# Bias by counts on VectorE, waits for single pieces, two quarters-first projections in the maxima banks, weights scaled on VectorE

### Which function is being tuned?

```python
def reference(x, src, dst, edge_attr_128, ...):
    x = x + gnn(_layernorm(x), [src, dst], edge_attr_128, ...)
    return x + ffn(_layernorm(x)[None], ...)[0]

def gnn(h, edge_index, edge_attr, ...):
    m = relu(concatenate([h[src], edge_attr], axis=1) @ W1.T + b1) @ W2.T + b2
    agg = segment_sum(m, dst)                # b2 arrives times the count of edges of a node
    gi, gh = agg @ W_ih.T + b_ih, h @ W_hh.T + b_hh
    i_r, i_z, i_n = split(gi, 3); h_r, h_z, h_n = split(gh, 3)
    r, z = sigmoid(i_r + h_r), sigmoid(i_z + h_z)
    n = tanh(i_n + r * h_n)
    h_new = (1 - z) * n + z * h
    return h + gamma * (h_new - run_mean) * rsqrt(run_var + 1e-5) + beta

def ffn(x, ...):
    idx_s, idx_t = argmax(route(mean(x))[:4]), argmax(route(mean(x))[4:])
    spatial = attention(layernorm_s(x), weights[idx_s])         # sq, sk, sv, then so
    temporal = xt + causal_attention(xt, weights[idx_t])        # tq, tk, tv, then to
    fused = cross_attention(spatial, temporal)                  # cq, ck, cv, then co
    x = x + fused
    return x + gelu(layernorm_mlp(x) @ mlp_w1.T + b1) @ mlp_w2.T + b2   # up0..up3, down
```

### What was edited?

The bias term of M leaves TensorE: the counts are kept on all 128 partitions and VectorE adds counts times bias to the bank, then ScalarE takes the high and VectorE the low. Gates r and z begin with the half that needs no M. "cq", the first key product of the cross block and "down" wait for single low pieces of their input in place of all. At the end of each attention block, the first three quarters (k = 0 to 2) of two sums of the projection are made in banks 5 and 6, one before the tail of the block and one behind it, and the last quarter follows when the last rows are split. The query weights of the chosen spatial expert are scaled by VectorE, and ScalarE writes the float32 value of the middle chunk's normed tiles, which VectorE did.

```diff
@@ -716,8 +712,9 @@
                             pool.wait_ge(t_mm, T_TILES[was][1])
                         else:
                             pool.wait_ge(agg_done, 1)
-                    pool.wait_ge(w_ld[n % 4], 16 * (n // 4 + 1))
-                    pool.tensor_scalar(raw, raw, scale, 1.0, ALU.mult, ALU.mult).then_inc(w_sc, 1)
+                    if name != "sq":
+                        pool.wait_ge(w_ld[n % 4], 16 * (n // 4 + 1))
+                        pool.tensor_scalar(raw, raw, scale, 1.0, ALU.mult, ALU.mult).then_inc(w_sc, 1)
 
                 def high():
                     pool.wait_ge(w_sc, n + 1)
...
@@ -813,7 +810,7 @@
 
         @block.tensor
         def _(pe):
-            def f_gemm(name, units, start_waits):
+            def f_gemm(name, units, start_waits, input_waits=None):
 
                 for s, v in start_waits:
                     pe.wait_ge(s, v)
@@ -826,9 +823,15 @@
                         todo = [(u, xp, s, r, k) for u, xp in units for k in range(KD)
                                 for s, r in ((0, 0), (0, 1), (1, 0))]
                         for m, (u, xp, s, r, k) in enumerate(todo):
+                            if input_waits and s == r == 0:
+                                for value in input_waits(u, k, c):
+                                    pe.wait_ge(f_lo, value)
                             mm = pe.matmul(bank[c][:, 0:w], slot(u)[:, s, k, bass.ds(i * 128, 128)],
                                            operand(xp, r, k, n0, w), start=(m == 0), stop=(m == len(todo) - 1))
                         mm.then_inc(f_mm, 1)
+
+            def low_of(name):
+                return lambda u, k, c: ([LOWS[name][0] + k * NC + c + 1 + NC] if k >= KD - 2 else [])
 
             def f_gemm_as_split(name, xp):
 
@@ -861,6 +864,8 @@
                         todo = [(x, u, k, s, r) for x, u in pairs for k in range(KD)
                                 for s, r in ((0, 0), (0, 1), (1, 0))]
                         for m, (x, u, k, s, r) in enumerate(todo):
+                            if u == "down3" and s == r == 0:
+                                pe.wait_ge(f_lo, LOWS["up3"][0] + (k + 1) * NC + NC)
                             mm = pe.matmul(bank[3 + b][0:P, :], x(s, k, bass.ds((2 * i + b) * P, P)),
                                            slot(u)[:, r, k, :], start=(m == 0), stop=(m == len(todo) - 1))
                         mm.then_inc(t_mm, 1)
...
@@ -959,18 +964,14 @@
                     pe.wait_ge(f_act, g0 + m + 1)
                     for k in range(KD):
                         for s, r in ((0, 0), (0, 1), (1, 0)):
-                            pe.matmul(bank[m % 3][:, 0:w], slot("w2")[:, s, k, i * 128:(i + 1) * 128],
-                                      split(4)[:, r, k, n0:n0 + w], start=(k == 0 and s == 0 and r == 0), stop=False)
-                    if m == 0:
-                        pe.wait_ge(c_s, 2)
-                    for s, r in ((0, 0), (0, 1), (1, 0)):
-                        mm = pe.matmul(bank[m % 3][:, 0:w], b2h[:, s, i * 128:(i + 1) * 128], cnth[:, r, n0:n0 + w],
-                                       start=False, stop=(s == 1))
+                            mm = pe.matmul(bank[m % 3][:, 0:w], slot("w2")[:, s, k, i * 128:(i + 1) * 128],
+                                      split(4)[:, r, k, n0:n0 + w], start=(k == 0 and s == 0 and r == 0),
+                                           stop=(k == KD - 1 and s == 1))
                     mm.then_inc(f_mm, 1)
 
-            for gate in "rz":
-                pe.wait_ge(w_split, SPLIT_AT["hh" + gate])
-                f_gemm(gate, [("ih" + gate, 6), ("hh" + gate, 3)], [(f_lo, f_split("M"))])
+            f_gemm("r", [("hhr", 3), ("ihr", 6)], [],
+                   lambda u, k, c: [LOWS["M"][0] + (c + 1) * KD + NC] if u == "ihr" and k == 0 else [])
+            f_gemm("z", [("hhz", 3), ("ihz", 6)], [])
 
             pe.wait_ge(w_split, SPLIT_AT["hhn"])
             g0 = F_TILES["n"][0]
...
@@ -1012,7 +1013,7 @@
                 elif x == KD:
                     pe.wait_ge(x_hi, KD)
                 elif x >= KD + 3:
-                    pe.wait_ge(x_lo, x - 2)
+                    pe.wait_ge(x_hi, x - 2)
                 for j in range(t_first, t_end):
                     mm = pe.transpose(bank[X_BANK[x]][:, (j - t_first) * P:(j - t_first + 1) * P], standard(j)[:, k, :],
                                       ident[0:P, 0:P])
...
@@ -1076,7 +1077,6 @@
                 if n == "s":
                     f_gemm_as_split("sq", x)
                 else:
-                    pe.wait_ge(f_lo, f_split({"t": "cq", "c": "to"}[n]))
                     pe.wait_ge(w_split, SPLIT_AT[n + "k" if n == "c" else n + "q"])
                 if n == "t":
                     f_gemm(n + "q", [(n + "q", x)], [])
@@ -1089,6 +1089,8 @@
                 n0, w = CH[c]
                 pe.wait_ge(f_act, F_TILES[name][0] + i * NC + c + 1)
                 for k in range(KD):
+                    if name == "ck" and i == 0 and k >= KD - 2:
+                        pe.wait_ge(f_lo, LOWS["to"][0] + k * NC + c + 1 + NC)
                     for s, r in ((0, 0), (0, 1), (1, 0)):
                         mm = pe.matmul(bank[c][:, 0:w], slot(name)[:, s, k, i * 128:(i + 1) * 128],
                                        operand(xp, r, k, n0, w), start=(k == 0 and s == 0 and r == 0),
...
@@ -1102,7 +1104,51 @@
                     for c in range(NC):
                         key_tile(name, xp, i, c)
 
-            def attention(a, x, source):
+            def first_quarters(name, xp, x, c):
+
+                n0, w = CH[c]
+                pe.wait_ge(w_split, SPLIT_AT[name])
+                pe.wait_ge(o_ev, x["p0"] + NC * (H // 2 - 1) + 1)
+                for k in range(KD - 1):
+                    for s, r in ((0, 0), (0, 1), (1, 0)):
+                        if name == "co":
+                            pe.matmul(bank[5 + c][0:P, :], split(xp)[:, s, k, c * P:(c + 1) * P], slot(name)[:, r, k, :],
+                                      start=(k == 0 and s == 0 and r == 0), stop=False)
+                        else:
+                            pe.matmul(bank[5 + c][:, 0:w], slot(name)[:, s, k, 0:128], split(xp)[:, r, k, n0:n0 + w],
+                                      start=(k == 0 and s == 0 and r == 0), stop=False)
+
+            def last_quarter(name, xp, c):
+
+                n0, w = CH[c]
+                for s, r in ((0, 0), (0, 1), (1, 0)):
+                    if name == "co":
+                        mm = pe.matmul(bank[5 + c][0:P, :], split(xp)[:, s, KD - 1, c * P:(c + 1) * P],
+                                       slot(name)[:, r, KD - 1, :], start=False, stop=(s == 1))
+                    else:
+                        mm = pe.matmul(bank[5 + c][:, 0:w], slot(name)[:, s, KD - 1, 0:128],
+                                       split(xp)[:, r, KD - 1, n0:n0 + w], start=False, stop=(s == 1))
+                mm.then_inc(t_mm if name == "co" else f_mm, 1)
+
+            def after_attention(a, name, xp):
+
+                for s, v in attention_over(a):
+                    pe.wait_ge(s, v)
+                for c in range(2):
+                    last_quarter(name, xp, c)
+                if name != "co":
+                    key_tile(name, xp, 0, 2)
+                    g0 = F_TILES[name][0]
+                    with pe.Fori(1, KD) as i:
+                        for c, (n0, w) in enumerate(CH):
+                            pe.wait_ge(f_act, g0 + i * NC + c + 1)
+                            todo = [(s, r, k) for k in range(KD) for s, r in ((0, 0), (0, 1), (1, 0))]
+                            for m, (s, r, k) in enumerate(todo):
+                                mm = pe.matmul(bank[c][:, 0:w], slot(name)[:, s, k, bass.ds(i * 128, 128)],
+                                               split(xp)[:, r, k, n0:n0 + w], start=(m == 0), stop=(m == len(todo) - 1))
+                            mm.then_inc(f_mm, 1)
+
+            def attention(a, x, source, name):
                 units, nu, nm = x["units"], len(x["units"]), len(x["maxima"])
                 firsts = {min(u for u in range(nu) if units[u][0] == c) for c in range(NC)}
 
@@ -1264,7 +1310,9 @@
                         pe.wait_ge(f_act, F_TILES[key][0] + (KD - 1) * NC + b + 1 + NC)
                     scores((0, 0, 0), u)
                 head_loop(head)
+                first_quarters(name, x["o"], x, 0)
                 tail(x, [(4, turn_rows)])
+                first_quarters(name, x["o"], x, 1)
 
             def attention_over(k):
 
...
@@ -1272,19 +1320,18 @@
 
 
             queries_keys(ATT[0], "xn")
-            attention(0, ATT[0], "xn")
-            f_gemm("so", [("so", 5)], attention_over(0) + [(w_split, SPLIT_AT["so"])])
-            f_gemm("cq", [("cq", 1)], [(f_lo, f_split("so")), (w_split, SPLIT_AT["cq"])])
+            attention(0, ATT[0], "xn", "so")
+            after_attention(0, "so", 5)
+            f_gemm("cq", [("cq", 1)], [], low_of("so"))
 
```

(123 more changed lines are left out.)

### Where does the old version spend its time?

One profiled execution on the slowest core, in us unless ns is written; L12 is line 12 of the kernel. 1 busy time (PEld: TensorE's weight loads), 2 busy tenths in 40 slices (PEclk: granted clock), 3 DMA queues, 4 the chain that ended last, 5 costly groups with the idle time before them and its releaser, 6 DMA issues.

```text
span 1897.8 us, 42002 instructions
## 1 busy us (share of the span) xinstructions
PE 1687.6 (89%) x14704; PEld 1111.6 (59%) x14704; DVE 1126.5 (59%) x1870; ACT 831.9 (44%) x1476; POOL 1038.9 (55%) x1100
## 2 busy tenths in 40 slices
PE   3699999989998798999998988888789999989998
PEld 2366666635556455666654556674456666644565
DVE  6556666641347666888842557773568888687200
ACT  2233333332114536666754346562156666554300
POOL 5666666562424705888882027773258888596000
PEclk9799999989998799999999999998899999999999
DMA  4466666711002411212221013323212122221000
GB/s 117 137 174 178 175 177 176 175 45 28 22 1 99 137 48 30 56 35 50 51 61 35 21 35 72 67 56 126 60 29 56 38 48 56 88 85 39 5 22 27
DMA packets 81722, 139.31 MB, mean 73 GB/s; under 512 B 31387, under 2 KB 38845, under 8 KB 80676
## 3 DMA queue, kind: packets, MB, share of 16 engines
q1 hardware_dynamic: 41330, 80.76, 16.7%
q0 software_dynamic: 35840, 41.15, 8.3%
q10 hardware_dynamic: 4384, 15.11, 2.2%
HBM read 93.16 MB, written 12.80 MB: 56 GB/s over the span
## 4 chain that ended last, share of the span: by engine, by line
PE 68%; DVE 17%; DMA 5%; issue 4%; ACT 4%; SPq 1%; POOL 1%; DVEq 0%; ACTq 0%; POOLq 0%
PE twin L829 13%; PE twin L1153 8%; DVE mxs L2049 6%; PE twin L914 6%; PE twin L1181 6%; PE twin L864 6%; PE twin L1121 5%; PE twin L1093 4%; PE twin L920 4%; PE twin L937 3%; PE twin L1246 3%; DMA pages<-pages 3%; PE twin L990 2%; DVE pages L2041 2%; PE twin L962 2%
## 5 line engine op out<-in xcount | busy, mean ns | idle before, releaser
L2049 DVE TENSOR_REDUCE mxs<-twin 125x1 f32<-125x500 f32 (+2 forms) x544 | 328.8, 640 | 95.2 <-PE twin L1121 94.4
L1153 PE MATMUL twin<-pages 128*125 128x500 f16 (+7 forms) x1312 | 317.9, 340 | 41.7 <-DVE pages L2041 35.5
L829 PE MATMUL twin<-pages,slots 128*128 128x500 f16 (+1 forms) x1584 | 292.9, 348 | 17.6 <-DVE pages L1710 4.9
L769 POOL TENSOR_TENSOR pages<-scratch,pages 125x500 f16<-125x500 f32 (+1 forms) x237 | 265.2, 1125 | 18.0 <-ACT pages L1551 3.4
L740 POOL DMA_INDIRECT pages<-proj_d,turns x160 | 198.8, 1243 | 108.7 <-PE twin L920 56.9
L829 PEld LDWEIGHTS twin<-pages,slots 128*128 x1584 | 157.1, 99 | 153.3 <-issue 35.3
L767 POOL CAST pages<-scratch 125x500 f16<-125x500 f32 x181 | 108.4, 599 | 247.3 <-ACT scratch L1546 246.9
L1121 PE MATMUL twin<-pages 128*125 128x500 f16 (+3 forms) x624 | 179.2, 347 | 35.9 <-DVE mxs L2049 18.0
L1710 DVE TENSOR_TENSOR pages<-scratch,pages 128x500 f16<-128x500 f32 (+3 forms) x120 | 86.9, 728 | 156.6 <-ACT pages L1357 152.7
L1416 ACT ACTIVATE pages<-twin 125x1024 f16<-125x1024 f32 x80 | 81.9, 1023 | 202.1 <-PE twin L920 202.1
L1153 PEld LDWEIGHTS twin<-pages 128*125 128x125 f16 (+1 forms) x1312 | 130.6, 136 | 55.2 <-issue 31.2
(11 more groups left out here) (232 smaller groups left out, 2826.4 us busy)
## 6 DMA issues: line engine op xcount, KB each, us to landing
pages<-pages SPq DMA_DIRECT2D x144, 156.2 KB, 3.0
pages<-in_eaT SPq DMA_DIRECT2D x40, 250.0 KB, 5.2
stage<-in_m1T SPq DMA_DIRECT2D x16, 256.0 KB, 6.2
stage<-in_m2T SPq DMA_DIRECT2D x16, 256.0 KB, 2.6
pages<-pages SPq DMA_DIRECT2D x12, 317.4 KB
turns<-pages SPq DMA_DIRECT2D x12, 317.4 KB
stage<-in_wihT SPq DMA_DIRECT2D x12, 256.0 KB, 2.7
stage<-in_whhT SPq DMA_DIRECT2D x12, 256.0 KB, 2.7
```

The lines of the kernel that those rows point to most:

```text
L769: pool.tensor_tensor(exps16(x, n, w, 1), exps32(x, n, w), exps16(x, n, w, 0), ALU.subtract).then_inc(p_low, 1)
L829: mm = pe.matmul(bank[c][:, 0:w], slot(u)[:, s, k, bass.ds(i * 128, 128)], operand(xp, r, k, n0, w), start=(m == 0), stop=(m == len(todo) ...
L1153: mm = pe.matmul(o, l, r, start=(m == 0), stop=(m == len(todo) - 1), skip_group_check=True)
L2049: dve.tensor_reduce(mxs[:, par, t:t + len(pieces), k0 // 500], b[0:P, 0:len(pieces) * w].rearrange("p (a n) -> p a n", a=len(pieces)), AX. ...
```

### What were the times without the change?

| what | value |
|---|---|
| median of 3 runs | 1894.07 us |
| the profiled execution's own time | 1899.56 us |
| its span | 1897.8 us |
| granted TensorE clock, mean | 0.966 of full |
| TensorE busy | 1687.6 us (89%) |
| VectorE busy | 1126.5 us (59%) |
| GpSimd busy | 1038.9 us (55%) |
| ScalarE busy | 831.9 us (44%) |
| chain that ended last: TensorE, VectorE, DMA | 68%, 17%, 5% |
| TensorE idle ahead of the last row transposes of the spatial block | 1.43 us |
| M stage, 395 to 438 us: TensorE, VectorE, ScalarE busy | 36.52, 20.70, 18.16 us |
| normed rows and router, 610 to 681 us: TensorE busy, granted clock | 57.00 us, 0.81 |
| "to" product in the chain of waits, 1296.42 us on | 21.91 us; the first key product of the cross block enters the chain at 1320.83 us |
| last four transposes of the cross block, then its first out tile | 1633.83 us, 1635.18 us |

### What was expected?

The prediction took TensorE to bound the kernel where the change acts. Its terms, 7.5 + 1.5 + 2.6 + 2.8 + 2.1 + 2.5 - 0.2 + 2.5 + 3.4, made 24.7 us, taken as 24: 1870 us, between 1862 and 1881.

### Faster or slower?

Run time went down by 1.4%.

The changed kernel takes 1867.66 us (median of 4 runs, 1864.81 to 1870.45) against 1893.61 us: 26 us less, a ratio of 0.986 with a 95% interval of 0.9839 to 0.9881. Beside 17 other runs of the kernel before it took 1866.12 us against 1897.15 us, a ratio of 0.9836 (0.9822 to 0.985), 31 us less. The profiled execution of after took 1864.81 us; that of before, 1899.56 us, took longer than the median of its kernel's runs, so the two traces differ by 34.6 us in their spans, more than the medians do.

A forecast was written before the change was run, and what follows sets the result against it.

The forecast's parts named there:

- The bias matmuls: In M: removing three bias matmuls per tile, 8 wide tiles at 0.73 us and 4 half-wide at about 0.41, gives 7.5 us.
- Gate r and the start of cq and of the temporal queries: Waits of 1.54 us before gate r, 2.77 before cq and 2.11 before the temporal queries go away.
- The two fillings at block ends: Matmuls fill TensorE's idle time: about 2.6 us at the spatial block's end, another 2.5 at the cross block's end.
- The cross block's opening: At the first cross keys: they lose a wait of about 2.5 us.
- The wait before down: Before down: a wait of 3.4 us goes, read as 1737.73 + 45.53 to 1786.63.
- Scaling and order: Scaled expert weights and the ScalarE copy move work among engines, in a stretch paced by ScalarE and VectorE: 0 to 1 us.

### Why was the prediction right in the total, and where its terms were off?

**The main cause is that work and waits of TensorE went off the path.** TensorE was busy for 1687.6 of 1897.8 us, and in the stretches that the change touches the others wait for it, so what it no longer does or waits for there mostly shows in the end. The four kinds of edit, each put alone on the kernel before, measured 14.5 us (bias by VectorE), 13.9 us (finer waits), 11.3 us (first quarters in the gaps) and 2.2 us, not told from zero (scaling and order). Together they gave 26.0 us in one comparison and 31.0 us in another. The forecast was 24 us, 1870 us, with a range of 1862 to 1881. That the total fits so well is in part luck: the terms for the cross keys and for down were 3.8 us too high together, while in the traces the bias matmuls, and the slow matmuls behind waits that the sum left out, gave more than that beyond it.

**The bias matmuls: right in the mechanism, the term a little small.** The forecast said 36 matmuls cost 7.5 us of M, and VectorE's two passes fit beneath. With that alone M with the wait behind it went from 37.9 to 30.3 us, 7.6 less; its matmuls gave 8.2 us, and 0.6 us of that came back as a longer wait before gate r. A wide tile started every 3.37 us with its three bias matmuls (405.38, 408.75) and every 2.53 us without (in that kernel VectorE takes the sums out at 414.29, 416.83 and 419.36), so the three cost 0.84 us and not the 0.73 us between their start and the next tile's. Three matmuls over a single row took 0.73 us, as much for each as for one over 128 rows (12 in 2.64 us); that is why a bias term is dear there. The Trainium skill, page "TensorE: Matmul & The Clock Gate", section "Why this matters for your kernels", says that a lone matmul over 32 rows takes the same time as one over 128; the trace agrees and goes further, with 0.24 us over a single row against 0.22.

**Gate r and the start of cq and of the temporal queries: right in the mechanism, and the sum left out a term.** The forecast counted idle time only: 1.54, 2.77 and 2.11 us, and 2.6 us filled at the end of the spatial block. The waits are gone. But from the values product to the temporal keys the kernel needed 374.2 us before and 362.7 and 364.4 us after, 9.8 to 11.5 us less where 7.5 were forecast. In the traces the missing term is the clock behind a wait. These two lines show cq before and after (the window and its length, the busy time of TensorE, its weight loads, VectorE, ScalarE and GpSimd, then TensorE's granted clock, the DMA share and GB/s):

```profile
1000.60:1030.00 29.40, 27.24 (x145) 14.45 (x145) 8.33 (x12) 13.27 (x24) 9.89 (x12) 0.94 0.18 45
981.80:1007.20 25.40, 25.40 (x146) 14.01 (x144) 9.93 (x12) 13.29 (x25) 17.55 (x19) 1.00 0.27 78
```

144 matmuls took 27.2 us at a mean granted clock of 0.94, part of them at 1.2 GHz, after TensorE had waited 2.77 us, and 25.4 us at 2.4 GHz throughout when it had not waited. Gates r and z (103.4 to 101.5 us) and down (111.2 to 109.1 us) show the same, with as many matmuls as before.

**This clock term is real in a trace and doubtful in the median.** With the waits left in place and filled with idle matmuls, r, z and cq ran at full clock too, yet the kernel took 1896.87 us against 1897.15, and its interval leaves at most 2.3 us of gain. Nor is a slow stretch bound to its wait: with only the scaling and order changed, cq ran at full clock behind a wait of 2.80 us and the next 144 matmuls ran slowly behind one of 2.08 us (27.24 us, 25.55 in the kernel before), so the two together took 52.8 us as before. The Trainium skill, page "TensorE: Matmul & The Clock Gate", Part 1 on the clock gate, says that the moment of the clock's change is not tied to the kernel, so that the count of slow matmuls varies between runs; the waits of 2.77 and 2.80 us, followed by 27.23 and 25.55 us of the same 144 matmuls, agree, as far as one profile of each of two kernels can show it.

**The two fillings at block ends: right.** The forecast gave 2.6 us at the spatial end, about 2.5 at the cross end, and 0.2 us lost at the temporal end. With the quarters alone the spatial block with "so" got 5.2 us shorter in its trace (2.6 of them idle time), of which 3.8 us were left by the first temporal keys; the row transposes came 0.3 us later. The cross end got 2.3 us shorter (31.4 to 29.1 us, from the four transposes ahead of the gap to the first product of up0), with the quarters alone and in the whole change. In the whole change the temporal block kept its length (226.6 and 227.6 us against 226.6), because "to" waits for the transfer of xt in any case.

**The cross block's opening: the removed wait gained nothing.** The forecast let 2.5 us of a wait before the first cross keys go and took 0.7 us off for transfers. The wait went (2.52 us in TensorE's timeline of before, none after), but the operand transfer behind the keys took 17.62 and 17.76 us instead of 15.08, and 17.59 with the finer waits alone. The traces suggest why. The reload of x (2500 KB) is issued when all matmuls of "to" are done, and in every kernel the operand transfer that TensorE waited for (one of six of 156.2 KB) landed at nearly the same distance behind that issue, however soon behind it was issued itself:

| kernel, times in us | reload of x issued | operand transfer issued | landed | reload to landing |
|---|---|---|---|---|
| before | 1319.38 | 1330.51 | 1345.59 | 26.2 |
| bias term alone | 1300.75 | 1313.41 | 1326.40 | 25.7 |
| quarters alone | 1317.44 | 1330.26 | 1343.11 | 25.7 |
| finer waits alone | 1305.30 | 1313.74 | 1331.33 | 26.0 |
| whole change | 1292.83 | 1301.27 | 1318.89 | 26.1 |
| whole change, second profile | 1296.49 | 1304.93 | 1322.69 | 26.2 |

In the two other kernels, scaling and order alone and filled waits, it was 26.3 and 26.2 us. From the last matmul of "to" to the first cross values product it thus took 28.0 us before and 27.8 and 28.0 us after. Moving or dropping the reload, which would prove that it holds the transfer, was not tried. The stretch from the xt transfer to the first cross keys still got 4.8 to 6.1 us shorter, but most of that is no work of the change: the xt transfer took 12.04 us in the profile of before, 10.18 and 11.54 after, and 10.04 and 10.32 us in the two kernels just named, which edit neither this transfer nor what it waits for, and with the bias term alone, the wait still in place, the stretch took 32.9 us, as in the whole change (32.6 and 33.9).

**The wait before down: mis-sized.** 3.4 us came from adding a start and a duration of the chain of waits, which leaves out matmuls that it does not pass through. TensorE's own timeline has the wait:

```profile
1737.73 46.80 PE L829 MATMUL twin<-pages,slots 128*128 128x500 f16 x252 [4.64 <-ACT pages L1357]
1786.63 3.59 PE L864 MATMUL twin<-pages 128*125 128x512 f16 x8 [2.10 <-DVE pages L1710]
```

It is 2.10 us. From the start of the first line to down the kernel gained 48.9 - 45.9 = 3.0 us (48.9 - 46.3 = 2.6 us in the second profile), the rest again in matmuls that ran faster.

**Scaling and order: the total was right, a piece was overlooked.** The forecast counted 0 to 1 us and did not mention that one candidate tile moved ahead on VectorE. That piece starts the router earlier, and the part led by 2.7 us after sq. At the values product the lead was gone, half of it in waits for VectorE and half in twelve matmuls that took 3.99 us instead of 2.54, and the part alone measured a ratio of 0.999 (0.9974 to 1.0005).

**What stays open.** Read at the edited places, the whole change gained 10.1 us in M with its wait, 1.9 in the gates, 11.5 from the spatial values to the temporal keys, 2.3 at the cross end, 3.0 ahead of down and 2.1 in down: 30.9 us (28.8 in its second profile), against medians of 26.0 and 31.0 us. But the bias edit's own stretches and the gates show 9.3 of its 14.5 us (the interval allows 12 to 19), and the quarters' two places about 6 of their 11.3. These two remainders make up most of the 11 us by which the parts' sum exceeds the whole. One account fits: the mean granted clock of the runs was 0.969 before and between 0.970 and 0.972 in each part and in the whole alike, so a few microseconds of each part may be one and the same gain, counted each time. But the kernel with filled waits had 0.971 as well and gained nothing, so this is argued and not shown.

### What carries over to other kernels?

Where one engine sets the pace of a stretch, read its own timeline at each stage border: a wait there for "all of the input", or idle time beside work whose input is mostly ready, can be bought back, unless what comes next is set by something else. Before the cross keys it was: the transfer behind them landed at a fixed distance from a reload, and 2.5 us of removed wait gained nothing. So ask what the engine will wait for next. In this kernel a bias by a one-row matmul cost as much as a full-height one; put it on the engine that takes the sum out, if that one has room. Take waits from the engine's timeline, not from sums over the chain, and do not count clock recovery behind a wait as a gain until a median shows it.

### What did the runs show of the hardware that was not expected?

- The same 144 matmuls behind nearly the same wait (2.77 and 2.80 us) took 27.23 us in one kernel and 25.55 us in another, and in the other the next 144 were the slow ones (27.24 us against 25.55).
- Keeping TensorE busy through five waits removed the slow matmuls behind three of them and left the total where it was (ratio 1.0002, 0.9988 to 1.0015).
- Removing 36 matmuls, which made their stage 7.6 us shorter, made the kernel 12 to 19 us faster, and four parts that measured 41.9 us alone measured 31.0 us together.
- A transfer of 156.2 KB that ran beside a reload of 2500 KB landed 25.7 to 26.3 us after the reload's issue, whether it was issued 8.4, 11.1 or 12.7 us after it.
- The temporal block, with no edit of its own inside, took from 224.3 to 231.1 us in the profiles of these kernels, with operand transfers of 2.8 to 4.3 us in its chain. A single trace is thus no measure for a few microseconds.
